# A routed feed-forward layer on spikes: one more group of w1 rows split into three bfloat16 parts

**Profiler page.** One profiled execution on the slowest core, in us unless ns is written; L12 is line 12 of the kernel. 1 busy time (PEld: TensorE's weight loads), 2 busy tenths in 40 slices (PEclk: granted clock), 3 DMA queues, 4 the chain that ended last, 5 costly groups with the idle time before them and its releaser, 6 DMA issues.

```text
span 59.4 us, 1213 instructions
## 1 busy us (share of the span) xinstructions
PE 50.8 (86%) x399; PEld 30.8 (52%) x399; DVE 35.8 (60%) x146; ACT 29.6 (50%) x51; POOL 21.9 (37%) x66
## 2 busy tenths in 40 slices
PE   2999999999997899898999999999999999990000
PEld 1316356664432444252976799765976566550000
DVE  3399999966979657998894089796600160332000
ACT  0499979961587866560160188920599920000000
POOL 5799999487031800747766000000000000004700
PEclk9999999999999999999999999999999999999955
DMA  0499999999999999436688328989999998000210
GB/s 0 115 331 317 337 333 315 373 356 355 349 336 349 346 351 357 120 64 168 257 309 306 117 75 298 337 304 379 347 346 382 377 382 304 21 0 0 93 63 11
DMA packets 13545, 14.82 MB, mean 250 GB/s; under 512 B 648, under 2 KB 13040, under 8 KB 13536
## 3 DMA queue, kind: packets, MB, share of 16 engines
q1 hardware_dynamic: 12608, 12.62, 65.0%
q0 software_dynamic: 816, 2.01, 10.3%
q10 hardware_dynamic: 112, 0.07, 0.4%
HBM read 13.08 MB, written 2.36 MB: 260 GB/s over the span
## 4 chain that ended last, share of the span: by engine, by line
PE 72%; DMA 7%; DVE 6%; issue 5%; POOL 4%; POOLq 0%; DVEq 0%
PE bank L772 24%; PE bank L562 13%; PE bank L752 10%; DMA w_got<-in_L_ffn_w_dram,w_index 7%; POOL out_dram L552 3%; PE bank L583 3%; PE bank L593 3%; PE bank L590 3%; PE bank L736 2%; PE bank L788 2%; PE bank L602 2%; PE bank L573 1%; PE bank L789 1%; DVE floors L1043 1%; PE bank L782 1%
## 5 line engine op out<-in xcount | busy, mean ns | idle before, releaser
L562 PE MATMUL bank<-ones_b 128*128 128x512 bf16 x49 | 14.4, 423 | 1.1 <-POOL ones_b L438 1.1
L772 PE MATMUL bank<-w_sb,spare_sb 128*64 128x256 f32 x128 | 14.7, 382 | 0.0
L772 PEld LDWEIGHTS bank<-w_sb,spare_sb 128*64 128x64 f32 x128 | 8.9, 137 | 4.5
L552 POOL DMA_INDIRECT out_dram<-floors,out_index x2 | 2.0, 1012 | 22.2 <-DVE floors L1234 21.9
L562 PEld LDWEIGHTS bank<-ones_b 128*128 128x128 bf16 x49 | 4.3, 104 | 5.4 <-issue 2.1
L1134 DVE TENSOR_SCALAR rate<-bank,pair_gate 128x256 f32<-128x256 f32 x4 | 1.9, 484 | 7.3 <-PE bank L772 7.2
L752 PE MATMUL bank<-ev_pair,w_got 128*128 128x128 f32 x48 | 5.9, 280 | 0.2 <-DMA w_got<-in_L_ffn_w_dram,w_index 0.2
L533 POOL DMA_INDIRECT w_got<-in_L_ffn_w_dram,w_index x4 | 4.1, 1017 | 5.1 <-ACT w_got L863 3.6
L752 PEld LDWEIGHTS bank<-ev_pair,w_got 128*128 128x128 f32 x48 | 5.5, 192 | 0.7 <-DMA w_got<-in_L_ffn_w_dram,w_index 0.7
L1034 DVE SCALAR_TENSOR_TENSOR x_lo<-x_sb,x_hi 128x512 fp32r<-128x512 f32 x7 | 4.7, 697 | 0.1
L874 ACT ACTIVATE x_hi<-x_sb 128x512 fp32r<-128x512 f32 x7 | 4.2, 623 | 0.4 <-DMA x_sb<-in_x_dram 0.4
(11 more groups left out here) (229 smaller groups left out, 88.9 us busy)
## 6 DMA issues: line engine op xcount, KB each, us to landing
w_sb<-in_L_ffn_w_dram SPq DMA_DIRECT2D x8, 1024.0 KB, 10.7
x_sb<-in_x_dram SPq DMA_DIRECT2D x8, 256.0 KB, 4.3
out_dram<-x_sb SPq DMA_DIRECT2D x1, 2048.0 KB, 14.7
cond<-in_cond_dram ACTq DMA_DIRECT2D x2, 32.0 KB, 2.2
w_got<-in_L_ffn_w_dram,w_index POOLq DMA_INDIRECT x4, 4.8
cond<-in_cond_dram SPq DMA_DIRECT2D x1, 32.0 KB, 1.9
x_rows<-in_x_dram,out_index POOLq DMA_INDIRECT x2, 3.8
out_dram<-floors,out_index POOLq DMA_INDIRECT x2, 3.0
```

Source lines behind the costliest of these rows:

```text
L552: g.indirect_dma_start(out=out_rows[:, :], out_offset=bass.IndirectOffsetOnAxis(ap=out_index[:, t:t + 1], axis=0), in_=ffn_out[:, t, :], i ...
L562: nc.tensor.matmul(bank[2][:, 0:4 * P], ones_b[:, :], ones_b[:, :].unsqueeze(1).to_broadcast([P, 4, P]), start=True, stop=True)
L772: mm = nc.tensor.matmul(Y[d % 2][at, :], hT[:, d % 2, f, at], w2_sb[:, 2 * d + side, f, :], start=(f == 0), stop=(f == FC - 1))
```

**Timings so far.**

- time, median of 3 runs: 60.8 us (60.69 to 61.53)
- the profiled execution: its own time, its span: 61.14 us, 59.4 us
- TensorE busy: 50.8 us (86% of the span)
- VectorE, ScalarE, GpSimd busy: 35.8, 29.6, 21.9 us
- chain that ended last, by engine: TensorE 72%, DMA 7%, VectorE 6%, issue 5%
- hidden products of the first group (16 in float32, L752): 2.05 us, from 28.25
- hidden products of the fourth group (24 in bfloat16, L736): 1.51 us, from 42.02
- a cast of 1024 columns on ScalarE (L966, L971): 1.04 us each
- a subtraction of 1024 columns on VectorE (L1195, L1200): 1.22 and 1.23 us
- a VectorE instruction with two inputs on 512 columns (L1034): 697 ns
- VectorE's fault terms (L1204 to L1218): from 39.27 to 41.15 us

**Reference program.**

```python
def _L0_cond_ref(inputs, initial_state):
    rates = jax.nn.relu(inputs) * DT                 # DT = 0.001
    c = initial_state[:, None, :] + jnp.cumsum(rates, axis=1)
    fl = jnp.floor(c)
    prev = jnp.concatenate([jnp.floor(initial_state)[:, None, :], fl[:, :-1, :]], axis=1)
    return (fl - prev) / DT

def _L0_ffn_ref(x, router_w, w1, w2):                # x: the spikes, K = 2, E = 8
    logits = x_flat @ router_w.T
    probs = jax.nn.softmax(logits, axis=-1)
    top_v, top_i = jax.lax.top_k(probs, K)
    top_v = top_v / jnp.sum(top_v, axis=-1, keepdims=True)
    for k in range(K):
        ...                                          # pos: rank of the token in its expert, keep = pos < C
        buf = jnp.zeros((E * C + 1, H), dtype=x.dtype).at[slot].add(x_flat * keep[:, None])
        expert_in = buf[:E * C].reshape(E, C, H)
        h = jax.nn.gelu(jnp.einsum('ech,ehf->ecf', expert_in, w1), approximate=False)
        y = jnp.einsum('ecf,efh->ech', h, w2)
        out = out + y.reshape(E * C, H)[...] * (gate * keep)[:, None]
    return out

x = x + _L0_ffn_ref(_L0_cond_ref(x, cond), router_w, w1, w2)
```

**Modification.** The third group's rows (d = 2) are now split in three bfloat16 parts like the fourth's, and each part of both groups is made in two halves of 512 columns with a semaphore count for each half; the parts of the third group lie in space that w1_got's first group and floors have left free. On VectorE the third group's subtractions stand ahead of the pairs' gates, and the fourth group's low part stands behind y's rest and to_out instead of ahead of y's rest. On ScalarE the fourth group's high part stands behind the second group's gelu, and its middle part behind the third group's gelu. Two counts of warming products fall by one (6 to 5 and 2 to 1). ScalarE copies the second half of the turned spikes ahead of lead_ones, and the first of the two limits is computed on VectorE.

```diff
--- before.py
+++ after.py
@@ -52,7 +52,7 @@
     WARM_ROUTER = 3
     WARM = (4, 4, 4, 6)
     FIRST_PARTS = (3, 5, 7)
-    WARM_MID = (3, 6, 3, 3, 2, 3)
+    WARM_MID = (3, 5, 3, 3, 1, 3)
     XG = TILES // 2
     SIGN_GROUPS = (1, 3, 5, 6)
     PLAIN_GROUPS = tuple(g for g in range(XG) if g not in SIGN_GROUPS)
@@ -172,7 +172,7 @@
         ev_info = sb("ev_info", [P, ST, E, MI], BF16)
         ev_lane = sb("ev_lane", [P, ST, E, EVENTS], BF16)
         spare_theta = spare_sb[:, :, :].rearrange("p j c -> p (j c)")
-        ev_pair = sb("ev_pair", [P, D - 1, PAIRS])
+        ev_pair = sb("ev_pair", [P, D - 2, PAIRS])
         pair_map = sb("pair_map", [P, ST, E, HALF], BF16)
         w1_index = sb("w1_index", [P, D], I32)
         w1_got = sb("w1_got", [P, D, FFN])
@@ -182,7 +182,11 @@
             "p (d f n) -> p d f n", d=2, f=FC)
         x_whole = rate[:, 1, :, :]
         w1_parts = sb("w1_parts", [P, 3, FFN], BF16)
-        ev_pair_b = sb("ev_pair_b", [P, PAIRS], BF16)
+        ev_pair_b = sb("ev_pair_b", [P, 2, PAIRS], BF16)
+        used_rows = w1_got[:, 0, :].bitcast(BF16)
+        w1_split = {D - 2: [used_rows[:, 0:FFN], used_rows[:, FFN:2 * FFN],
+                            floors[:, 2:RING, :, :].rearrange("p r a c -> p (r a c)")],
+                    D - 1: [w1_parts[:, q, :] for q in range(3)]}
         w1_rest = rate[:, 2:RING, :, :].rearrange("p r a c -> p (r a c)")
         y = rate[:, 0, :, :]
         y_hi = sb("y_hi", [PAIRS, 2, H], F32R)
@@ -721,20 +725,24 @@
                 i = f - (FIRST_PARTS[n - 1] + 1 if n else 0)
                 return bank[2 + n][:, i * PAIRS:(i + 1) * PAIRS]
 
-            def last_hidden():
-
-                d = D - 1
-                pe.wait_ge(map_out, D)
-                pe.wait_ge(w1_hi_set, 1)
-                pe.wait_ge(w1_mid_set, 1)
-                pe.wait_ge(w1_lo_set, 1)
+            def split_hidden(d):
+
+                pe.wait_ge(map_out, d + 1)
                 for half in range(2):
-                    pe.wait_ge(h_done, 2 * (d - 3) + half + 1)
+                    n = 2 * (d - D + 2) + half + 1
+                    pe.wait_ge(w1_hi_set, n)
+                    pe.wait_ge(w1_mid_set, n)
+                    pe.wait_ge(w1_lo_set, n)
+                    if d == 2:
+                        pe.wait_ge(h_first_done, len(FIRST_PARTS))
+                    else:
+                        pe.wait_ge(h_done, 2 * (d - 3) + half + 1)
                     for i in range(CH):
                         f = half * CH + i
                         for q in range(3):
                             mm = nc.tensor.matmul(HID[d % 2][half][:, i * PAIRS:(i + 1) * PAIRS],
-                                                  w1_parts[:, q, f * P:(f + 1) * P], ev_pair_b[:, :], start=(q == 0), stop=(q == 2))
+                                                  w1_split[d][q][:, f * P:(f + 1) * P], ev_pair_b[:, d - D + 2, :],
+                                                  start=(q == 0), stop=(q == 2))
                     mm.then_inc(h_ready, 1)
 
             def hidden(d):
@@ -796,10 +804,10 @@
             project(0)
             take_pairs()
             hidden(1)
-            hidden(2)
+            split_hidden(2)
             project(1)
             combine(0)
-            last_hidden()
+            split_hidden(3)
             project(2)
             combine(1)
             project(3)
@@ -932,14 +940,13 @@
             nc.scalar.activation(apart[:, :], levels_ps[1], ACT.Square, scale=-1.0, bias=level[:, 1:2]).then_inc(apart_set, 1)
             act.wait_ge(apart_set, 1)
             nc.scalar.activation(spikes[:, 1, :], apart[:, :], ACT.Relu, scale=-1.0, bias=1.0).then_inc(spiked2, 1)
+            act.wait_ge(turned_s, ST)
+            nc.scalar.copy(spikesT[:, :, P:2 * P], turned_ps[1]).then_inc(spikesT_out2, 1)
             act.wait_ge(lead_set, 1)
             nc.scalar.activation(lead_ones[:, :], ones_b[:, :], ACT.Copy, scale=lead[:, 0:1]).then_inc(lead_ones_set, 1)
-            act.wait_ge(turned_s, ST)
-            nc.scalar.copy(spikesT[:, :, P:2 * P], turned_ps[1]).then_inc(spikesT_out2, 1)
             act.wait_ge(inactive_set, 2)
-            for t in range(ST):
-                nc.scalar.activation(limit[:, t, :], first_two[:, :], ACT.Identity, scale=inactive[:, t:t + 1],
-                                     bias=room_left[:, t:t + 1]).then_inc(limit_set, 1)
+            nc.scalar.activation(limit[:, 1, :], first_two[:, :], ACT.Identity, scale=inactive[:, 1:2],
+                                 bias=room_left[:, 1:2]).then_inc(limit_set, 1)
             clear_got(2)
             act.wait_ge(placed2, 1)
             nc.scalar.copy(ev_info[:, :, :, 2], pair_place_ps).then_inc(pairs_set, 1)
@@ -961,17 +968,32 @@
                 nc.scalar.activation(x_over[:, :, :].rearrange("p j c -> p (j c)"), x_sb[:, :, :].rearrange("p j c -> p (j c)"),
                                      ACT.Relu, bias=x_bound[:, 0:1], accum_out=faults[:, 0:1]).then_inc(x_seen, 1)
 
+            HF = FFN // 2
+
+            def high_parts(d):
+                act.wait_ge(w1_in[d], 16)
+                for half in range(2):
+                    at = slice(half * HF, (half + 1) * HF)
+                    nc.scalar.copy(w1_split[d][0][:, at], w1_got[:, d, at]).then_inc(w1_hi_set, 1)
+
+            def middle_parts(d):
+                for half in range(2):
+                    at = slice(half * HF, (half + 1) * HF)
+                    act.wait_ge(w1_rest_set, 2 * (d - D + 2) + half + 1)
+                    nc.scalar.copy(w1_split[d][1][:, at], w1_rest[:, at]).then_inc(w1_mid_set, 1)
+
             first_gelu()
-            act.wait_ge(w1_in[D - 1], 16)
-            nc.scalar.copy(w1_parts[:, 0, :], w1_got[:, D - 1, :]).then_inc(w1_hi_set, 1)
-            for d in range(1, D):
-                gelu(d)
-                if d == 1:
-                    act.wait_ge(w1_rest_set, 1)
-                    nc.scalar.copy(w1_parts[:, 1, :], w1_rest).then_inc(w1_mid_set, 1)
-                round_y(d - 1)
-                if d == 2:
-                    check_x()
+            high_parts(2)
+            middle_parts(2)
+            gelu(1)
+            high_parts(3)
+            round_y(0)
+            gelu(2)
+            middle_parts(3)
+            round_y(1)
+            check_x()
+            gelu(3)
+            round_y(2)
 
             act.wait_ge(verdict_set, 1)
             with act.If(act.value_load(verdict[0:1, 0:1]) != P * NV):
@@ -1095,6 +1117,8 @@
             link(v.tensor_scalar(unused[:, :], list_ps[:, :, 2 * LIST], 0.0, FAR, ALU.is_equal, ALU.mult))
             v.tensor_scalar(room_left[:, :], unused[:, :], -1.0, float(CAP + 1), ALU.mult, ALU.add).then_inc(inactive_set, 1)
 
+            dve.wait_ge(inactive_set, 2)
+            v.tensor_scalar(limit[:, 0, :], first_two[:, :], inactive[:, 0:1], room_left[:, 0:1], ALU.mult, ALU.add).then_inc(limit_set, 1)
             dve.wait_ge(logits, 1)
             for t in range(ST):
                 loose(v.max(best[:, t, :], logit_s[:, t, :]))
@@ -1123,7 +1147,7 @@
                 v.tensor_scalar(w1_index[:, d:d + 1], MAP[d][:, 0:1], MAP[d][:, 1:2], 2 * d * H - 1 + FAR, ALU.add, ALU.add).then_inc(indexed, 1)
 
             def pair_events(d):
-                v.tensor_scalar(ev_pair[:, d, :] if d < D - 1 else ev_pair_b[:, :], slot_off[:, 0:PAIRS], MAP[d][:, 2:3], None,
+                v.tensor_scalar(ev_pair[:, d, :] if d < D - 2 else ev_pair_b[:, d - D + 2, :], slot_off[:, 0:PAIRS], MAP[d][:, 2:3], None,
                                 ALU.is_equal).then_inc(map_out, 1)
 
             def take_y(d):
@@ -1186,19 +1210,35 @@
                                           None, ALU.is_equal)
                 ins.then_inc(pairs_mapped, 1)
 
+            HF = FFN // 2
+
+            def rest_parts(d):
+                if d > D - 2:
+                    dve.wait_ge(w1_lo_set, 2)
+                for half in range(2):
+                    at = slice(half * HF, (half + 1) * HF)
+                    dve.wait_ge(w1_hi_set, 2 * (d - D + 2) + half + 1)
+                    v.tensor_tensor(w1_rest[:, at], w1_got[:, d, at], w1_split[d][0][:, at], ALU.subtract).then_inc(w1_rest_set, 1)
+
+            def low_parts(d):
+                for half in range(2):
+                    at = slice(half * HF, (half + 1) * HF)
+                    dve.wait_ge(w1_rest_set, 2 * (d - D + 2) + half + 1)
+                    dve.wait_ge(w1_mid_set, 2 * (d - D + 2) + half + 1)
+                    v.tensor_tensor(w1_split[d][2][:, at], w1_rest[:, at], w1_split[d][1][:, at], ALU.subtract).then_inc(w1_lo_set, 1)
+
+            rest_parts(2)
+            low_parts(2)
             dve.wait_ge(pair_mm, 1)
             link(v.tensor_copy(pairs[:, :, :], pair_ps))
             link(v.tensor_tensor(pair_a[:, :], pairs[:, :, 0], pairs[:, :, 1], ALU.add))
             link(v.tensor_tensor(pair_gate[:, :], pair_a[:, :], pairs[:, :, 2], ALU.add))
             take_y(0)
```

(9 more changed lines are left out.)

**Outcome.** The kernel now needs 1.2% more time.

The changed kernel takes 61.94 us (median of 10 runs, 61.52 to 62.58), the kernel before 61.23 us (10 runs, 60.69 to 61.8). The ratio is 1.0119, with a 95% interval from 1.0069 to 1.017: slower by 0.42 to 1.04 us. The profiled execution took 61.86 us, with a span of 60.1 us; that of before took 61.14 us.

A forecast was written before the change was run, and what follows sets the result against it. The prediction took TensorE to bound the kernel where the change acts. Its terms summed as +1.0 - 0.25 = +0.75 us, for a forecast time of 61.5 us, range 60.6 to 62.2.

The forecast's parts named there:

- The hidden products: Third group's hidden products on TensorE: fall from 2.05 to about 1.4 us, so TensorE reaches the last projection 0.5 us earlier.
- The third group's parts in time: The third group's bfloat16 parts, costing ScalarE 2.2 us and VectorE 2.5 us, should be ready in time.
- The path on VectorE: From ScalarE's end of the second group's gelu at 36.76, VectorE's work through the fault terms ends near 43.4 us.
- From the scaling to the last gelu: After the second y's scaling: the last gelu, 4.84 us behind it before, now starts near 48.25, first half done near 48.8.
- Together: Late stretch as a whole: the last projection starts about 1.0 us later than its 47.74, waiting for the last gelu.
- The front: Ahead of the gathers: fewer warming products and the turned spikes copied first give 0.25 us together.
- One warming product less: Ahead of the list fetch on TensorE: one product less (0.23 us) starts the fetch some 0.2 us earlier.
- the earlier copy of the turned spikes: Ahead of the gathers: copying the turned spikes first is worth up to 0.07 us.

**Why the prediction was right, and which of its terms were mis-sized.**

The main cause of the slowdown is a chain of fixed orders on two engines. VectorE now makes the fourth group's low part and its fault terms before it scales the second y; ScalarE's x check (3.71 us) stands behind the rounding of that y, and the last group's gelu behind the check; so TensorE waits 0.95 us for that gelu ahead of the last projection. With the check alone moved ahead of the rounding the wait was gone and the kernel took 60.91 us, 0.9873 (0.9811 to 0.9935) of the kernel before, where the changed kernel is at 1.0119 (1.0069 to 1.017). With the scaling alone moved ahead of the fault terms the wait was gone as well, and the last projection came 0.98 us earlier; the ratio was 0.990 (0.9817 to 0.9983), from four runs, two of which ran at a lowered clock and took 62.7 us. That these engines take their work in the written order is also what the Trainium skill states, in "PSUM — Partial Sum Buffer", section "Engine vs sequencer instructions", of ScalarE, VectorE and GpSimd ("strict FIFO"); the trace agrees: the check needs nothing of the second y and yet ScalarE stood idle for 3.38 us in front of that y's rounding.

- The hidden products. I forecast that TensorE comes to the last stretch 0.5 us earlier. It does: the second projection starts at 37.71 for 37.84, in a trace that is 0.33 us later at the first gather of w1 rows, so 0.46 us earlier. The gain is real, and with the check moved it reached the end: from the first gather of w1 rows to the last scatter of the output it is 31.06 us, 31.43 in the kernel before.
- The third group's parts in time. I forecast this, and they were: the last of its low parts ended at 36.17, and its products followed the second group's with no gap.
- The path on VectorE. I forecast that the fault terms end near 43.4 and the y is scaled then. With the 0.33 us taken off the trace has 42.95. The start was right: the subtraction for the fourth group's rest began at 37.68, 37.35 with the 0.33 taken off, and my sum has 37.36. Too long was what followed. I added the durations of instructions that VectorE runs one behind another; from start to start they took 1.21 for 1.3, 0.34 for 0.4, 1.05 for 1.13, 1.20 for 1.25 and 1.80 for 1.9 us: 5.60 for 5.98.
- From the scaling to the last gelu I took the 4.84 us of the kernel before, and it was 4.53 us (43.28 to 47.81), as the check now followed the rounding with no gap. From the start of that gelu to the projection I had 0.55 us, and it was 0.83: the first half took 0.57, and 0.26 more went by before the projection started. So the gelu had less room than I took. It had started 1.34 us ahead of the last projection (46.40 and 47.74; I wrote 1.41), of which 0.83 are needed and 0.51 were room.
- Together: I forecast a last projection 1.0 us later, and by distances it is 0.57 us later (24.21 us behind the first gather for 23.64). This is the mis-sized term. With only the split and the new order the kernel measured 1.0069 (1.0026 to 1.0113) of the kernel before, that is 0.42 us (0.16 to 0.69), and the interval holds 0.57 and not 1.0; its median is 0.69 us above that of the kernel before.
- The front, that is, what the change does ahead of the gathers of w1 rows (one warming product less at two places, the turned spikes copied first, one limit on VectorE). I forecast 0.25 us gained; the traces show 0.14, and with the front alone the time was 1.0012 (0.9963 to 1.0061) of that before: nothing that can be measured. One warming product less gave 0.11 us and not 0.23: the list fetch starts 2.31 us behind the start of the spike count's signs for 2.42. Before, it started 0.26 us behind the end of the lists (16.99 for 16.73), and with one product less it still starts 0.15 us behind it (17.35 for 17.20). What is left of the 0.14 us, 0.03, is all that the earlier copy of the turned spikes can have given.

The forecast of +0.75 us stands beside a measured +0.71, and that it came so close is in part luck: the loss was put too high (1.0 for 0.57) and so was the gain in front of it (0.25 for 0.14). The forecast time of 61.5 us is 0.4 under the measured 61.94, because it was added to 60.8, the median of three runs of the kernel before, and ten runs gave 61.23. The traces' distances give 0.57 - 0.14 = 0.43 us, the low end of the measured interval (0.42 to 1.04). What the rest of the median's difference is, if it is more than scatter, the runs don't tell.

**What to carry to other kernels.**

A long piece of work that nothing waits for (here a check of 3.71 us) is harmless only where the queue puts it into idle time; ask what stands right ahead of it and right behind it, and how much room both have, before work is added on another engine that feeds either. The room to read is the distance from the gelu's end to the product that needs it, not the engine's busy share: ScalarE was busy for half of the span, and still ended the wait. And when instructions of one engine follow each other, add their distances from start to start, not their durations: over six microseconds the difference was 0.4 us.

**What the runs showed of the hardware.**

**The beginning of the kernel is not the same from execution to execution.** The second place of warming products, code that no kernel here changed, took 0.97 us in the timeline of before (the first row) and 1.46 us in that of the changed kernel (the second):

```profile
4.89 0.97 PE L562 MATMUL bank<-ones_b 128*128 128x512 bf16 x3
```

```profile
4.89 1.46 PE L566 MATMUL bank<-ones_b 128*128 128x512 bf16 x3
```

Three such products take 0.81 us later on, at full rate. In the six traces the start of the spike count's signs on ScalarE lies between 14.57 and 16.45 us; what makes up the whole of that spread is not shown. It is more than the change is worth, and it is why one trace against another says little by its end. The granted clock stands at 1.00 in the rows of this stretch in both, so it is the durations that show it: one such product took 379 ns at its fastest among the first eleven of before, and 607 ns among those of the changed kernel. The Trainium skill, "TensorE: Matmul & The Clock Gate", section "What's actually happening", says of the products at 1.2 GHz at a kernel's start that their number is "run-variable"; the two traces agree.

**In the kernels with fewer warming products the clock sometimes fell.** The mean granted clock of the core was between 0.937 and 0.946 in 7 of the 35 executions of the four kernels that have five and one warming products at two places (in 3 of 12 with the front alone, in 2 of 7 with the check moved, in 2 of 4 with the scaling moved, in none of the changed kernel's 12), and in none of the 36 executions with six and two, whose lowest was 0.964. The profiled execution with the scaling moved is one of the 7. The row of the granted clock on its page, in tenths of full rate, in 40 slices of 1.52 us:

```profile
PEclk9999999999999996579999999999999999999855
```

And three stretches of it (the stretch; its length; busy time of PE, PEld, DVE, ACT and POOL; PEclk, DMA share, GB/s):

```profile
23.20:24.90 1.70, 1.65 (x19) 0.86 (x20) 0.76 (x4) 1.05 (x2) 0.00 (x0) 0.55 0.69 217
24.90:27.90 3.00, 3.00 (x22) 1.41 (x21) 2.60 (x17) 1.26 (x3) 1.09 (x1) 0.68 0.04 15
28.20:50.00 21.80, 21.51 (x218) 15.67 (x217) 15.71 (x66) 13.71 (x23) 5.01 (x5) 1.00 0.84 277
```

The granted clock is 1.00 up to 23.0 us, 0.88 from there to 23.5, 0.50 (the level of 1.2 GHz) from 23.5 to 26.0, 0.60 from 26.0 to 27.0 and 1.00 (2.4 GHz) from then on. So it fell shortly before 23.5 us, among the small products of the routing, ahead of which TensorE had run the one warming product that is left at its place (22.52) and then stood without work for 0.35 us; and it rose again before the hidden products. Three warming products took 1.30 us there and 0.67 in the changed kernel, and the first gather came 9.91 us behind the signs instead of 9.39. The chain that ended last, first with the scaling moved, then in the changed kernel:

```profile
23.81 1.30 PE bank L566 x3
```

```profile
22.39 0.67 PE bank L566 x3
```

So the 0.14 us gained ahead of the gathers may be paid back with about 0.5 us (9.91 for 9.39) in some executions. The times of whole executions do not show this plainly: the two with the lowered clock took 62.69 and 62.66 us with the scaling moved (the others 61.13 and 60.46), but 60.56 and 60.91 with the check moved (the other five 60.19 to 62.41). No run changed the warming products alone, so which part of the front brings this on is open; the changed kernel's own loss has nothing to do with it, as none of its 12 executions shows it.

**What a float32 product costs.** The hidden layer of a group is eight float32 products, and the profile lists them as 16 rows; three bfloat16 parts are 24 products and 24 rows. In the changed kernel's chain that ended last both stand one behind the other:

```profile
34.45 1.98 PE bank L760 x16
36.44 1.34 PE bank L743 x24
```

One float32 product took 1.98 / 8 = 0.25 us and one bfloat16 product 1.34 / 24 = 0.056 us, 4.4 times less, so three parts save a third of the group's time: 0.64 us of 1.98 here, before what the order behind it takes back. The Trainium skill, "FP8 and Floating Point Precision", section "TensorE Precision Notes", has four passes through the array for a float32 product; the trace agrees roughly, with 4.4.
